# When each node's rank is scaled, stored and weighed: rearranging the hand-over between two gather layers

### What does this kernel compute?

```python
def _gnn_layer(x, row, col, W, b, g, beta):
    neigh = x[col]
    agg = segment_sum(neigh, row, n)
    deg = maximum(segment_sum(1, row, n), 1)
    h = (x + agg / deg) @ W.T + b
    mu, var = mean(h, -1), mean((h - mu)**2, -1)
    return silu((h - mu) * rsqrt(var + EPS) * g + beta)   # called twice

# mixing branch, ahead of its pointwise work:
h = conv1d(h, w_qkv, pad=2)           # batchnorm over all nodes:
xn = (h - mean) * rsqrt(var + 1e-05)  # gamma * xn + beta, then relu, ...
x = x + gnn(xn) + mix(xn)
x = x + ffn(layernorm(x))
```

### Which lines change?

Each rank group's tiles are scaled from two halves after their variance on, one tile per half (two from rank 40 on), not from half 112 in fives. The last two groups (one rank each) are scaled one half after their variance. SiLU and store still start at half 112, now six to a half, in the half of their scaling at the latest. On ScalarE the SiLUs come before the roots of a half; around the last root an activation on a constant is put before it (Sqrt) and behind it (Silu). Each store of a tile is two DMAs, of 112 and of 13 partitions. In the sort phase the covariance's weighing, the channel sums, and the two reciprocals move: weighing from gap (14,0) to (14,1), taking the sums from (14,1) to (15,0), the reciprocals from (15,0) and (16,0) to (16,0) and (16,1). 30 rows rather than 24 are normalised ahead of the sort levels.

```diff
-NORM_FIRST = 24
-NORM_TILES = dict(zip(GRAM_TILES, ((24, 28), (28, 32), (32, 36), (36, 40), (40, 44), (44, 48), (48, 50), (50, 50), ...
+NORM_FIRST = 30
+NORM_TILES = dict(zip(GRAM_TILES, ((30, 31), (31, 35), (35, 36), (36, 40), (40, 41), (41, 45), (45, 46), (46, 50), (50, 50), ...
...
-Z_FROM, Z_EACH = 112, 5
...
+ROOT_LAG = [2] * (len(FIRST_GROUPS) - 2) + [1, 1]
+SILU_FROM, SILU_EACH = 112, 6
+def in_turn(first, each):
+    at, half = [], 0
+    for k in range(NT):
+        half = max(half, first(k))
+        if at[-each(k):] == [half] * each(k):
+            half += 1
+        at.append(half)
     return at
-Z_HALF = scaled_halves()
-LAST_HALF = Z_HALF[-1] + 1
+FIRST_GROUP_OF = [g for g, n in enumerate(FIRST_GROUPS) for _ in range(n)]
+Z_HALF = in_turn(lambda k: VAR_HALF[FIRST_GROUP_OF[k]] + ROOT_LAG[FIRST_GROUP_OF[k]], lambda k: 1 if k < 40 else 2)
+SILU_HALF = in_turn(lambda k: max(SILU_FROM, Z_HALF[k]), lambda k: SILU_EACH)
+LAST_HALF = max(SILU_HALF[-1], Z_HALF[-1])
...
@@ scalar, sort levels
+                if level == 15:
+                    act.wait_ge(s("bnvar_ready"), 1)
+                    act.activation(prod[:, 1, :], prod[:, 0, :], ACT.Sqrt).then_inc(s("bnstd_ready"), 1)
...
-                if level == 14:
-                    act.wait_ge(s("bnvar_ready"), 1)
-                    act.activation(prod[:, 1, :], prod[:, 0, :], ACT.Sqrt).then_inc(s("bnstd_ready"), 1)
@@ scalar, first_steps(half)
-                    for g in range(len(FIRST_GROUPS)):
-                        if VAR_HALF[g] + 1 == half:
-                            ts = first_group(g)
-                            act.wait_ge(s("var_ready"), g + 2)
-                            act.activation(cols[:, 1, ts], cols[:, 0, ts], ACT.Sqrt).then_inc(s("std_ready"), 1)
-                    due = [k for k in range(NT) if Z_HALF[k] + 1 == half]
+                    due = [k for k in range(NT) if SILU_HALF[k] == half]
                     for k in due:
                         act.wait_ge(s("z_ready"), k + 1)
                         act.activation(acc[:, k, 0:D], acc[:, k, 0:D], ACT.Silu).then_inc(s("silu_done"), 1)
                     for k in due:
                         act.wait_ge(s("silu_done"), k + 1)
-                        act.dma_start(table_d[1][:, store_tile(k), :], acc[:, k, 0:D].unsqueeze(1)).then_inc(s(f"x1_stored{k // 10}"), 16)
+                        tile = store_tile(k)
+                        for p in PARTS:
+                            act.dma_start(table_d[1][p, tile, :], acc[p, k, 0:D].unsqueeze(1)).then_inc(s(f"x1_stored{k // 10}"), 16)
+                    for g in range(len(FIRST_GROUPS)):
+                        if VAR_HALF[g] + ROOT_LAG[g] - 1 == half:
+                            ts = first_group(g)
+                            if ts.stop == NT:
+                                act.activation(warm[:, 0:1], ones[:, 0:1], ACT.Sqrt)
+                            act.wait_ge(s("var_ready"), g + 2)
+                            act.activation(cols[:, 1, ts], cols[:, 0, ts], ACT.Sqrt).then_inc(s("std_ready"), 1)
+                            if ts.stop == NT:
+                                act.activation(warm[:, 1:2], ones[:, 0:1], ACT.Silu)
@@ tensor: normal_sums moved behind gap (14, 0)
-                if level == 14:
-                    normal_sums()
                 y_settled(level, 0)
...
+                if level == 14:
+                    normal_sums()
                 if level == 15:
@@ vector, in_gap
-                if (level, back) == (14, 0):
+                if (level, back) == (14, 1):
                     weigh_sums()
-                if (level, back) == (14, 1):
+                if (level, back) == (15, 0):
                     take_sums()
-                if (level, back) == (15, 0):
+                if (level, back) == (16, 0):
                     invert(0)
-                if (level, back) == (16, 0):
+                if (level, back) == (16, 1):
                     invert(1)
@@ vector, first layer: at the start of a half, no longer in first_steps
-                        if VAR_HALF[g] + 2 == half:
+                def scale_rows(half):
+                    for g in range(len(FIRST_GROUPS)):
+                        if VAR_HALF[g] + ROOT_LAG[g] == half:
                             ts = first_group(g)
                             dve.wait_ge(s("std_ready"), g + 2)
                             link(dve.reciprocal(cols[:, 2, ts], cols[:, 1, ts]))
...
                     for half in range(LAST_HALF + 1):
+                        scale_rows(half)
                         sums_and_slot(half)
                         first_steps(half)
```

More of the change, by code:

```diff
@@ L71 @@
 HIN = 6
-NORM_FIRST = 24
-NORM_TILES = dict(zip(GRAM_TILES, ((24, 28), (28, 32), (32, 36), (36, 40), (40, 44), (44, 48), (48, 50), (50, 50), (50, 50), (50, 50), (50, 50), (50, 50))))
+NORM_FIRST = 30
+NORM_TILES = dict(zip(GRAM_TILES, ((30, 31), (31, 35), (35, 36), (36, 40), (40, 41), (41, 45), (45, 46), (46, 50), (50, 50), (50, 50), (50, 50), (50, 50))))
 Y_FIRST, Y_PART, Y_PARTS = 18, 5, 4
@@ L171 @@
 VAR_HALF = [SUM_HALF[FIRST_START[g] + n - 1] for g, n in enumerate(FIRST_GROUPS)]
-Z_FROM, Z_EACH = 112, 5
[L175 to L183, removed]
-    return at
-Z_HALF = scaled_halves()
-LAST_HALF = Z_HALF[-1] + 1
+ROOT_LAG = [2] * (len(FIRST_GROUPS) - 2) + [1, 1]
[7 more added lines that the diff above has]
+        at.append(half)
+    return at
+FIRST_GROUP_OF = [g for g, n in enumerate(FIRST_GROUPS) for _ in range(n)]
+Z_HALF = in_turn(lambda k: VAR_HALF[FIRST_GROUP_OF[k]] + ROOT_LAG[FIRST_GROUP_OF[k]], lambda k: 1 if k < 40 else 2)
+SILU_HALF = in_turn(lambda k: max(SILU_FROM, Z_HALF[k]), lambda k: SILU_EACH)
+LAST_HALF = max(SILU_HALF[-1], Z_HALF[-1])
 CLEAR_HALF = {116: 0, 118: 1, 120: 2, 122: 3}
@@ L515, in gps_kernel @@
         order_row = sb("order_row", [1, NT], I32)
+        warm = sb("warm", [P, 2])
         ps = ctx.enter_context(nc.psum_tensor("ps", [P, 8, 512], F32))
@@ L559, in first_rows_stored @@
             for g in range(NT // 10):
-                engine.wait_ge(s(f"x1_stored{g}"), 160)
+                engine.wait_ge(s(f"x1_stored{g}"), 320)
         def all_mix_stored(engine):
@@ L1940, in clear_rows @@
             def clear_rows(g):
-                dve.wait_ge(s(f"x1_stored{g}"), 160)
+                dve.wait_ge(s(f"x1_stored{g}"), 320)
                 link(dve.memset(acc[:, 10 * g:10 * g + 10, :], 0.0))
```

### What did one profiled run look like?

The page is one execution under the profiler, slowest core; times in us unless marked ns, Lnnn a source line. Parts: engine busy times, 40 slices in busy tenths (PEclk is TensorE's granted clock), DMA queues, the critical chain, the costliest instruction groups (busy, mean ns, idle before and its releaser), DMA issues. The chain is left out here.

```text
span 2606.1 us, 35573 instructions
## 1 busy us (share of the span) xinstructions
PE 2090.8 (80%) x8924; PEld 1546.5 (59%) x8924; DVE 1549.5 (59%) x3744; ACT 1583.9 (61%) x3866; POOL 1533.4 (59%) x1587
## 2 busy tenths in 40 slices
PE   1678669999999999987654778788787877886799
PEld 0566347777777776766443555565565655564478
DVE  7998976878778877776474134344344443356411
ACT  5431138888888888886554555566556655565322
POOL 0000057777777777777765777777777777773000
PEclk9899769999999999998877889899889998898799
DMA  8220034444444444444443444444444444443412
GB/s 204 69 89 10 30 89 118 125 127 127 124 127 124 125 125 124 126 121 117 134 156 106 117 134 123 129 128 136 133 123 134 128 127 134 123 128 106 105 40 60
DMA packets 145157, 300.24 MB, mean 115 GB/s; under 512 B 31588, under 2 KB 89618, under 8 KB 143087
## 3 DMA queue, kind: packets, MB, share of 16 engines
q0 software_dynamic: 75264, 205.62, 27.4%
q10 hardware_dynamic: 52000, 51.21, 6.5%
q1 hardware_dynamic: 17698, 41.13, 5.8%
HBM read 259.44 MB, written 38.40 MB: 114 GB/s over the span
## 5 line engine op out<-in xcount | busy, mean ns | idle before, releaser
L717 POOL DMA_INDIRECT whole<-table,arena_a x1568 | 1526.4, 973 | 604.4 <-issue 476.3
L1344 PE MATMUL ps<-whole 128*125 x3968 | 1025.6, 411 | 274.6 <-SPq L621 135.7
L1344 PEld LDWEIGHTS ps<-whole 128*125 128x125 f32 x3968 | 789.1, 203 | 472.1 <-issue 343.3
L1976 DVE TENSOR_TENSOR whole<-ps,whole 125x257 f32 (+1 forms) x496 | 210.0, 423 | 761.4 <-PE ps L1344 735.0
L855 ACT ACTIVATE arena_b<-iota_row,arena_a 128x125 f32<-128x125 f32 (+1 forms) x1496 | 459.0, 387 | 74.9 <-issue 39.4
L857 ACT ACTIVATE whole<-arena_b,ones 128x1000 f32<-128x1000 f32 (+1 forms) x248 | 279.9, 1129 | 8.1
L846 ACT ACTIVATE arena_b<-iota_row,arena_a 128x125 bf16<-128x125 f32 x488 | 153.5, 388 | 35.7 <-issue 22.9
L2030 DVE RECIPROCAL whole<-whole 125x512 f32<-125x512 f32 x50 | 167.7, 3353 | 1.7
L1363 PE MATMUL ps<-arena_b,whole 128*125 128x384 f32 x400 | 156.3, 514 | 0.0
L1048 ACT ACTIVATE whole<-whole 125x512 f32<-125x512 f32 x50 | 31.6, 632 | 181.4 <-DVE whole L2168 181.1
L706 POOL IOTA whole<- 1x992 f32 x1 | 0.9, 947 | 237.4 <-DVEq L1760 237.4
(11 more groups left out here) (425 smaller groups left out, 2999.6 us busy)
## 6 DMA issues: line engine op xcount, KB each, us to landing
whole<-table,arena_a POOLq DMA_INDIRECT x1568
arena_a<-table ACTq DMA_DIRECT2D x100, 125.0 KB
whole<-xn_rows ACTq DMA_DIRECT2D x50, 125.0 KB
mix_rows<-whole ACTq DMA_DIRECT2D x50, 125.0 KB
table<-whole ACTq DMA_DIRECT2D x50, 125.0 KB
arena_b<-in_x_dram ACTq DMA_DIRECT2D x50, 125.0 KB
arena_b<-mix_rows ACTq DMA_DIRECT2D x50, 125.0 KB
x_rows<-whole ACTq DMA_DIRECT2D x50, 125.0 KB
```

What stands on the lines that cost most here:

```text
L717: pool.indirect_dma_start(gat[:, GRP * slot + k, 0:D], None, table[l], bass.IndirectOffsetOnAxis(ap=s_dst[:, n:n + 1], axis=0)).then_inc(s ...
L1344: mm = pe.matmul(ps[0:PT, banks[at % len(banks)], 0:width], onehot[:, ROUND * (r % 2) + QS * k + n, :], gat[:, bass.ds(slots[QS * k + n], ...
L1976: dve.tensor_tensor(to, ps[0:PT, banks[at % len(banks)], 0:width].unsqueeze(1), to, ALU.add).then_inc(s("agg_added"), 1)
```

### What were the times without the change?

| what | us |
|---|---|
| median of 3 executions | 2612.68 (2609.61 to 2612.72) |
| the profiled execution, its own time | 2608.05 |
| its span in the trace | 2606.1 |
| first gather of layer one starts | 340.6 |
| last gather of layer one starts | 1352.8 |
| first gather of layer two starts | 1382.96 |
| GpSimd busy / idle before its gathers, whole span | 1526.4 / 604.4 |
| one scaling: two VectorE operations | 0.48 and 0.48 |
| one SiLU on ScalarE | 0.4 |
| VectorE, TensorE busy from 700 to 800 | 79.03, 94.89 of 100 |

### What was expected?

The prediction took GpSimd's issue of a gather about every 1.25 us to pace both layers. It summed 2612.7 - 6 (hand-over) + 1 (sort) = 2607.7 and predicted 2607.5 us, range 2602 to 2616.

### What happened to the run time?

New time over old: 1.0016, so close to no change.

| | before | after |
|---|---|---|
| median, us | 2611.34 (34 runs, 2603.68 to 2615.39) | 2615.96 (33 runs, 2606.33 to 2620.74) |
| ratio of the times | 1 | 1.0016 (95% interval 1.001 to 1.0022) |
| profiled execution, us; its span | 2608.05; 2606.1 | 2614.04; 2612.1 |
| first gather of layer one starts | 340.6 | 344.0 |
| last gather of layer one starts | 1352.8 | 1358.3 |

A forecast was written before the change was run, and what follows sets the result against it.

The forecast's parts named there:

- sort phase, start of the first gather: Before layer one's gathers: covariance wait saves about 1 us, second reciprocal costs 2.55 us, fewer normalisations return about 1; net 1 us lost.
- first gather stream: Middle of layer one: forty scalings of about 1 us each in halves 26 to 110 were expected to be absorbed.
- last gather of layer one to first of layer two: Hand-over between the layers: 1.5 us off the path to the last store's issue plus 4.5 us from its landing, 6 us gained.
- VectorE waits for TensorE's sums, so the scalings are absorbed: Halves 26 to 110 of layer one: VectorE's 73.4 us of waiting for sums was to take in forty scalings.
- a filled gather ring: Layer one: scalings delay additions, TensorE cannot catch up; a third of 40 us reaching GpSimd gives about 2620 us.
- The landing of the last store: End of layer one: a store in two parts lands in about 2 us, GpSimd started 8.0 us after issue; 4.5 us gained.
- The part of the root and the table load: Hand-over: the 1.28 us table load runs beside the scaling; 1.5 us off the path from root to the last store's issue.

### Why was the prediction wrong?

Predicted were 2607.5 us, counted from the 2612.7 us of the first three executions: 6 us gained at the hand-over between the layers, 1 us lost in the sort, and nothing in between. Measured is 0.16% more time: 2615.96 against 2611.34 us. Set side by side, term by term, from the means of the traces:

| term | predicted, us | by the traces, us |
|---|---|---|
| sort phase, start of the first gather | +1 | +1.1 |
| first gather stream | 0 | +4 |
| last gather of layer one to first of layer two | -6 | -0.6 |
| sum | -5 | +4.5 (time measured: +4.2) |

Two steps failed. The forty scalings were put at nothing, and cost about 4 us: without that term the kernel would be about as fast as before. And the hand-over was to give 6 us, and gave almost none, for the most part because the last store landed no sooner (4.5 us of the 6).

**The main cause of the loss: the scalings moved into the busy halves of layer one stretch GpSimd's gathers.** The step "VectorE waits for TensorE's sums, so the scalings are absorbed" failed. They were absorbed by VectorE, whose waits for sums fell from 73.4 to 56.3 us, and no gather waited for a free slot more than before. But GpSimd sets the time of this layer, and its gather instructions take longer when VectorE does certain work beside them. Four executions with moved scalings took 1014.2 to 1018.0 us for the 784 gathers, mean 1015.5; two without took 1010.9 and 1012.2, mean 1011.5: 4 us. With forty such scalings added to the kernel before, and nothing else touched, the stream took 1023.8 us and the kernel 0.48% or 12.5 us more (the medians lie 10.1 us apart), and the gathers' busy time rose from 771.63 to 783.77 us. In the changed kernel the cost is smaller, since the old place of the scalings, the last gathers of the layer, got its own back: 5.3 us were lost by gather 700 and 2.6 came back between it and the last. The loss is in the duration of the gathers: their busy time up to gather 700 is 5.6 us above the mean of the two traces without. No run put the scalings alone back to their old place, so that all of the 4 us is theirs is argued from these steps. The strongest way to the other side that the prediction named, a filled gather ring, had the right cause and the wrong path: waits for a slot stayed at 3.4 us in the whole layer (3.7 before).

What the trace shows of the mechanism, in the kernel before (start, us, engine, line, operation):

```profile
657.57 3.35 DVE L2030 RECIPROCAL whole<-whole 125x512 f32<-125x512 f32 x1
658.06 0.94 POOL L717 DMA_INDIRECT whole<-table,arena_a  x1 [0.30 <-issue]
659.31 0.94 POOL L717 DMA_INDIRECT whole<-table,arena_a  x1 [0.30 <-issue]
660.56 0.94 POOL L717 DMA_INDIRECT whole<-table,arena_a  x1 [0.30 <-issue]
660.96 0.75 DVE L2034 SCALAR_TENSOR_TENSOR whole<-whole,sm 125x512 f32<-125x512 f32 x1
661.62 0.48 DVE L2039 SCALAR_TENSOR_TENSOR whole<-whole,sm,arena_b 125x256 f32<-125x256 f32 x1
661.80 1.12 POOL L717 DMA_INDIRECT whole<-table,arena_a  x1 [0.30 <-issue]
```

Gathers under a reciprocal of 3.35 us, which reads one tensor, take 0.94 us; the one that starts while an operation on two tensors runs takes 1.12. The gather before it meets such an operation only 0.4 us after its start and takes 0.94. The whole layer says the same. Of the 784 gathers of the kernel before, the 181 that start while VectorE works on two tensors in SBUF (operations over 0.3 us) take 1.10 us on the mean, and the other 603 take 0.95; the 100 that lie wholly within one of the long reciprocals take 0.942 to 0.949; the 86 that start beside VectorE's additions of sums, which read one tensor in PSUM and one in SBUF, take 0.95. With the forty extra scalings 206 gathers start beside an operation on two tensors in SBUF, and take 1.13 us on the mean.

With one-tensor operations of somewhat more total time (45.0 against 38.4 us) in the place of the extra scalings the stream grew by 3.8 us and the kernel by 3.9 us, a third. The Trainium skill, page "SBUF — State Buffer", section "SBUF: two separate sides", states that VectorE and GpSimd share a pair of ports to SBUF as an exclusive lock, which a fast one-tensor operation of VectorE holds, and that GpSimd then can't write the descriptors of a DMA that it issues. The one-tensor operations agree with it in kind: the gathers grew, and 26 of these 120 operations were themselves stretched, up to 0.59 us against 0.35. By that page a VectorE operation with two SBUF inputs shuts out only a GpSimd operation that reads SBUF. It doesn't say whether issuing a gather is one, though the rows name `arena_a`, where the row numbers lie in SBUF, as an input of it. Here such operations cost the gathers three times as much as the one-tensor ones; the measurement decides. The 59 gathers that overlap one of the extra two-tensor scalings are together 6.3 us longer than at 0.944 us each, so at most about half of the 12 us lies in them; the rest is in other gathers. Why those grew, and in which way a gather is held up, is open.

**The landing of the last store was mis-sized.** I took 2 us for a store in two parts, from stores at the kernel's end, and 4.5 us of gain (8.0 to 2 us would even be 6). It took 7.7 us from issue to the next gather, against 8.0 before; with one DMA a tile it took 7.6. The split brought nothing. What holds the store up are the weight loads, one of 512 KB, that SyncE issues beside it: held back until the tiles are stored, they leave 2.75 us from issue to gather, and the kernel took 2606.56 us, against 2611.01 with the loads in their place (both with the old sort). From last gather to next first gather it is then 24.6 us instead of 28.1. A landing is only comparable at equal traffic.

**ScalarE's issues weren't counted.** Two DMAs a tile, six tiles a half, made twelve issues of about 0.33 us in a row. One-hot tiles came late, 17.9 us of TensorE's waits in the last 100 us of the layer are put down to them (0 before), and the last addition came 15.1 us after the last gather. In two more traces with the pairs it was 15.0 and 16.5 us, in four with the old hand-over 12.2 to 15.0, and with one DMA a tile 9.9, in one trace. The time with one DMA a tile was 2.4 us less, within the uncertainty of the two. So the pairs, meant to end the hand-over sooner, seem to have used up what the earlier scalings had won there: from last gather to next first gather it is 28.1 us with the change, 22.9 us with one store a tile, and 27.4 to 30.1 us in the four kernels with the old hand-over. By which wait they did so isn't shown, since TensorE's idle time in that stretch as a whole was no longer than before (39.0 us against 42.7).

**The part of the root and the table load was right.** From the last addition to the issue of the last store the time fell from 7.1 to 5.35 us, 1.7 us, where 1.5 us were predicted; to the next gather it fell from 15.1 to 13.0 us.

**The sort was about right, net.** From level 14 to the first gather the changed phase took 106.8 and 107.6 us, where six traces of the old one took 103.8 to 104.5: 3 us lost, by the reciprocal that no longer hides (2.54 us) and the channel sums that VectorE now waits 3.51 us for. The levels before it were shorter, 107.8 and 109.2 us against 109.5 to 112.7. So the first gather starts 1.1 us later on the mean, against 1 predicted; single traces scatter by 2.8 us, so that the match is this close is luck. The sort changed alone measured 1.0004 (0.9993 to 1.0015), the hand-over alone 1.0008 (0.9999 to 1.0017); neither is apart from 1 by itself, and their sum, 1.0012, is near the 1.0016 of both.

The agreement of the terms' sum, 4.5 us, with the 4.2 measured is closer than they are sharp: a single trace of a stream varies by 1 to 3 us.

### What carries over to other kernels?

Idle time of one engine isn't free if what fills it slows the engine that sets the time: where GpSimd paces the kernel with DMAs, compare the duration of its instructions, or the spacing of their starts, before and after, and not only its waits. Put two-tensor VectorE work where GpSimd is not the limit. Before a DMA is split for a quicker landing, look at what else is in flight at that moment, and count the issues against the engine that has to make them.

### What did the runs show of the hardware that I had not expected?

- Forty pairs of two-tensor VectorE operations, 125 x 256 in fp32, 38.4 us of VectorE time, lengthened 784 gathers by 12 us in all; thrice forty one-tensor operations, 45.0 us of it, lengthened them by 3.8 us. Neither made the gathers wait longer for a slot (2.9 and 3.6 us, 3.7 without). A reciprocal of 3.35 us on one tensor left the gathers under it at 0.94 us.
- It was the gathers that start while a two-tensor operation runs that were long: 1.10 us on the mean of 181, against 0.95 us for the other 603.
- A store of 125 KB was 7.6 to 8.2 us from issue to the waiter's start beside 768 KB of loads issued at about the same time, whether in one part or in two, and 2.75 us without them.
- Issuing a DMA on ScalarE's queue took 0.33 us each with two a tile (median of 100) and 0.28 us with one (median of 50); single ones took up to 1.8 and 1.7 us.
